# A perceiver block on one core: a gated load order, transposes by DMA in the second phase, and another order near the end

## The edit

It touches four things.

- **Loads.** SP waits until w_xq has landed before it issues x2 and x3.
- **Hidden layer turned by DMA.** For tiles 0 to 5 (`TURNED = T - 2`) the 16 PE transposes and two ACT copies go; SP issues two `dma_start_transpose` (128x1024 bf16, SBUF to SBUF) a tile, each when its half of `hq` is written, after `feed_down` of the tile before. `feed_down` waits for their landing, DVE's next write of `hq` too. The stores of the tiles are issued behind them.
- **b2 by POOL.** POOL adds `row_b2` to the token tile as soon as DVE has written `y_sb` from it (`add_second_bias`), and `add_forward` becomes one DVE instruction that adds the scaled result to the tile.
- **The ending.** In `tail(7)` PE does the first half of `feed_down(5)` between `retention_scores` and `turn_quantised`, and only one quarter of `feed_up(6)` ahead of `turn_retained`, which goes to another bank. Behind `tail(7)` DVE, ACT and PE work in another order; ACT rounds both halves of `h` of tile 6 and the second half of tile 7, and DVE copies the second half of tile 7's `hqT`.

```diff
...
             load_weight(0)
+            staged_ready(sp, 0)
...
             sp.dma_start(row_b1[:, :], b_1.unsqueeze(0).broadcast_to([P, FF])).then_inc(b1_landed, 16)
-            with sp.Fori(0, T) as t:
+            def turn_hidden(t):
+                if later(t):
+                    sp.wait_ge(ffn_projected, t)
+                for half in range(2):
+                    sp.wait_ge(h_ready, 2 * t + 1 + half)
+                    sp.dma_start_transpose(hqT[:, half * FC // 2:(half + 1) * FC // 2, :],
+                                           hq[:, half * FF // 2:(half + 1) * FF // 2]).then_inc(hT_landed[half], 16)
+            def store(t):
                 sp.wait_ge(out_ready, t + 1)
                 sp.dma_start(out[bass.ds(t * P, P), :], X[:, bass.ds(t, 1), :].rearrange("p t d -> p (t d)")).then_inc(stored, 16)
+            for t in range(TURNED):
+                turn_hidden(t)
+                if t:
+                    store(t - 1)
+            with sp.Fori(TURNED - 1, T) as t:
+                store(t)
...
 
-            def turn_retained(t, fed):
+            def turn_retained(t, fed, to=7):
                 if later(fed):
-                    pe.wait_ge(ffn_biased, fed)
+                    pe.wait_ge(out_ready, fed)
                 pe.wait_ge(rT_kept, t + 1)
                 for c in range(C):
-                    last = pe.transpose(bank[7][:, c * P:(c + 1) * P], rT_sb[:, c, :], idf[:, :])
+                    last = pe.transpose(bank[to][:, c * P:(c + 1) * P], rT_sb[:, c, :], idf[:, :])
...
                     if f % (FC // 2) == 0:
-                        pe.wait_ge(hT_kept, 2 * t + 1 + f // (FC // 2))
+                        if isinstance(t, int) and t >= TURNED:
+                            if t == T - 1 and f:
+                                pe.wait_ge(hT_kept_late, 1)
+                            else:
+                                pe.wait_ge(hT_kept, 2 * (t - TURNED) + 1 + f // (FC // 2))
+                        else:
+                            pe.wait_ge(hT_landed[f // (FC // 2)], 16 * t + 16)
...
                 turn_queries_keys(t)
-                if down and more:
-                    turn_hidden(t - 2)
                 project_tokens(t, 3, down)
                 retention_scores(t, down, more)
-                if down and more:
-                    feed_down(t - 2)
+                if down:
+                    feed_down(t - 2, range(FC) if more else range(FC // 2))
                 if more:
                     turn_tokens(t + 1)
                 if back:
                     turn_quantised(t - 1)
                 retain(t)
-                if back:
-                    feed_up(t - 1, (0, 1))
-                turn_retained(t, 0 if not down else t - 1 if more else t - 2)
-                if back:
-                    feed_up(t - 1, (2, 3))
+                if more:
+                    if back:
+                        feed_up(t - 1, (0, 1))
+                    turn_retained(t, t - 1 if down else 0)
+                    if back:
+                        feed_up(t - 1, (2, 3))
+                else:
+                    feed_up(t - 1, (0,))
+                    turn_retained(t, 0, 1)
+                    feed_up(t - 1, (1, 2, 3))
...
 
-            pe.wait_ge(h_biased, 4 * (T - 2) + 2)
-            turn_hidden(T - 3)
-            pe.wait_ge(r_scaled, T)
-            feed_down(T - 3, range(FC // 2))
             turn_gated(T - 1)
             feed_down(T - 3, range(FC // 2, FC))
-            project_gated(T - 1, 1, False)
+            project_gated(T - 1, 0, False)
             turn_hidden(T - 2)
             feed_down(T - 2, range(FC // 2), 2)
             turn_quantised(T - 1)
-            feed_down(T - 2, range(FC // 2, 3 * FC // 4), 2)
             pe.wait_ge(h_biased, 4 * (T - 1))
+            pe.wait_ge(hT_kept, 2)
             feed_up(T - 1, range(4))
-            feed_down(T - 2, range(3 * FC // 4, FC), 2)
+            feed_down(T - 2, range(FC // 2, FC), 2)
             turn_hidden(T - 1)
-            pe.wait_ge(ffn_biased, T - 2)
+            pe.wait_ge(out_ready, T - 2)
...
 
+            def round_hidden(t, half, scales):
+                act.wait_ge(h_step, 4 * t + 4)
+                part = h_sb[:, half * FF // 2:(half + 1) * FF // 2]
+                act.activation(part, part, ACT.Identity, bias=rounding[:, :], scale=scales[:, 2:3]).then_inc(h_rounded_ahead, 1)
             activate_hidden(T - 2, 0)
             activate_hidden(T - 2, 1)
-            keep_hidden(T - 3, 0)
-            keep_hidden(T - 3, 1)
             activate_hidden(T - 2, 2)
+            gated_high(T - 1)
             activate_hidden(T - 2, 3)
-            gated_high(T - 1)
+            round_hidden(T - 2, 0, last_quant)
+            round_hidden(T - 2, 1, last_quant)
             keep_hidden(T - 2, 0)
             keep_hidden(T - 2, 1)
             keep_quantised(T - 1)
             for n in range(4):
                 activate_hidden(T - 1, n)
+            round_hidden(T - 1, 1, h_quant)
             keep_hidden(T - 1, 0)
-            keep_hidden(T - 1, 1)
...
 
+            def add_second_bias(t):
+                pool.wait_ge(y_scaled, t + 1)
+                at = X[:, bass.ds(t, 1), :].rearrange("p t d -> p (t d)")
+                pool.tensor_tensor(at, at, row_b2[:, :], ALU.add).then_inc(b2_added, 1)
             def deviations(t):
 
                 invert_deviation(t_norm, eps_ln, 1, t + 2, t_moments, t_veps, t_rstd, t + 1)
                 invert_deviation(y_norm, eps_ln, 1, t, y_moments, y_veps, y_rstd, t - 1)
                 add_bias(t + 1)
+                add_second_bias(t - 1)
...
             invert_deviation(y_norm, eps_ln, 1, T - 1, y_moments, y_veps, y_rstd, T - 2)
+            add_second_bias(T - 2)
             invert_deviation(r_norm, eps_retention, 1, T, r_moments, r_veps, r_rstd, T - 1)
             invert_deviation(y_norm, eps_ln, 1, T, y_moments, y_veps, y_rstd, T - 1)
+            add_second_bias(T - 1)
...
 
-            def quantise_hidden(t, half, scales=h_quant):
+            def round_hidden(t, half, scales=h_quant):
                 part = slice(half * FF // 2, (half + 1) * FF // 2)
                 dve.tensor_scalar(h_sb[:, part], h_sb[:, part], scales[:, 2:3], ROUND, ALU.mult, ALU.add).then_inc(h_rounded, 1)
-                dve.wait_ge(h_rounded, 2 * t + half + 1)
+            def limit_hidden(t, half, rounded=None):
+                part = slice(half * FF // 2, (half + 1) * FF // 2)
+                dve.wait_ge(*(rounded or (h_rounded, 2 * t + half + 1)))
+                if half == 0 and isinstance(t, int) and t == T - 1:
+                    dve.wait_ge(h_turned, 2)
+                elif half == 0 and later(t):
+                    dve.wait_ge(hT_landed[0], 16 * t)
+                    dve.wait_ge(hT_landed[1], 16 * t)
                 dve.tensor_scalar(hq[:, part], h_sb[:, part], ROUND, QB, ALU.subtract, ALU.min).then_inc(h_ready, 1)
 
-            def scale_retained(t):
+            def scale_retained(t, place=7):
 
                 dve.wait_ge(r_turned, t + 1)
-                moments_of(bank[7][:, :], r_norm, r_stats, r_moments, t + 1, 6)
+                moments_of(bank[place][:, :], r_norm, r_stats, r_moments, t + 1, 6)
                 dve.wait_ge(r_moments, t + 1)
-                dve.scalar_tensor_tensor(out=r_sb[:, :], in0=bank[7][:, :], scalar=r_norm[1][:, 0, 0:1],
+                dve.scalar_tensor_tensor(out=r_sb[:, :], in0=bank[place][:, :], scalar=r_norm[1][:, 0, 0:1],
...
 
-            def add_forward(t, part=h_sb[:, 0:D], scales=h_quant, place=7):
+            def add_forward(t, scales=h_quant, place=7):
 
                 dve.wait_ge(ffn_projected, t + 1)
-                dve.scalar_tensor_tensor(out=part, in0=bank[place][:, :], scalar=scales[:, 3:4],
-                                         in1=row_b2[:, :], op0=ALU.mult, op1=ALU.add).then_inc(ffn_biased, 1)
-                dve.wait_ge(ffn_biased, t + 1)
-                dve.tensor_tensor(tile(t), tile(t), part, ALU.add).then_inc(out_ready, 1)
+                dve.wait_ge(b2_added, t + 1)
+                dve.scalar_tensor_tensor(out=tile(t), in0=bank[place][:, :], scalar=scales[:, 3:4],
+                                         in1=tile(t), op0=ALU.mult, op1=ALU.add).then_inc(out_ready, 1)
...
             bias_hidden(T - 2, 0)
+            scale_retained(T - 1, 1)
             bias_hidden(T - 2, 1)
-            scale_retained(T - 1)
             gate_retained(T - 1)
             bias_hidden(T - 2, 2)
             bias_hidden(T - 2, 3)
-            measure_part(T - 2, 0, 4)
-            measure_part(T - 2, 1, 4)
             gated_low(T - 1)
-            measure_part(T - 2, 2, 4)
-            measure_part(T - 2, 3, 4)
+            for n in range(4):
+                measure_part(T - 2, n, 4)
             scale_hidden(T - 2, 4, 2 * (T - 2) + 4, last_quant)
-            dve.wait_ge(h_turned, 2 * (T - 2))
-            quantise_hidden(T - 2, 0, last_quant)
-            add_retained(T - 1, 1)
```

(43 more changed lines are left out.)

## The program it belongs to

```python
x = x + xattn(layernorm(x), ctx, ctx, mask, ...)      # 16 heads of 32, softmax over 257 keys
x = x + attn(layernorm(x), ...)                       # retention: (Q K^T * decay) V, layernorm, * swish(x Wg), @ Wo
x = x + ffn(layernorm(x), W1, b1, W2, b2)

def bitlinear(x, W, b):                               # used twice in ffn, gelu between
    w_scale = clip(mean(abs(W)), EPS)
    Wq = clip(round(W / w_scale), -1, 1) * w_scale
    x_scale = clip(max(abs(x), axis=-1), EPS)
    xq = clip(round(x * (127 / x_scale)), -128, 127) * (x_scale / 127)
    return einsum("bnd,hd->bnh", xq, Wq) + b
```

## The kernel as it stood

| | us |
|---|---|
| median of 3 runs (759.6 to 760.78) | 759.66 |
| the profiled execution's own time | 759.65 |
| its span | 757.9 |
| PE busy in the span | 718.3 (95%) |
| DVE, ACT, POOL busy | 419.6, 325.7, 187.4 |

### Its profile

One profiled execution on the slowest core, in us unless ns is written; L12 is line 12 of the kernel. 1 busy time (PEld: TensorE's weight loads), 2 busy tenths in 40 slices (PEclk: granted clock), 3 DMA queues, 4 the chain that ended last, 5 costly groups with the idle time before them and its releaser, 6 DMA issues.

```text
span 757.9 us, 18684 instructions
## 1 busy us (share of the span) xinstructions
PE 718.3 (95%) x7449; PEld 585.3 (77%) x7464; DVE 419.6 (55%) x1100; ACT 325.7 (43%) x699; POOL 187.4 (25%) x151
## 2 busy tenths in 40 slices
PE   4999999999999999999999999998979999999875
PEld 1789888888888898888888888786857877776542
DVE  4832333333655435534532333376378998989785
ACT  3425555463443344443434443653134443453232
POOL 2510000002976565564610000001101101111010
PEclk9999999999999999999999999999889999999998
DMA  7242234332231232221112113541000000000000
GB/s 249 91 171 85 95 114 142 106 106 79 92 112 47 79 109 73 75 87 49 45 31 62 31 31 106 206 169 68 1 1 15 0 14 14 0 14 15 1 14 28
DMA packets 33956, 53.63 MB, mean 71 GB/s; under 512 B 2416, under 2 KB 23152, under 8 KB 32656
## 3 DMA queue, kind: packets, MB, share of 16 engines
q1 hardware_dynamic: 29168, 36.05, 14.7%
q0 software_dynamic: 3328, 16.78, 6.4%
q10 hardware_dynamic: 1440, 0.53, 0.3%
HBM read 51.19 MB, written 2.16 MB: 70 GB/s over the span
## 4 chain that ended last, share of the span: by engine, by line
PE 89%; DVE 5%; DMA 2%; issue 2%; ACT 1%; POOL 0%; SPq 0%; POOLq 0%; DVEq 0%; ACTq 0%
PE bank L228 67%; PE bank L565 4%; PE bank L406 4%; PE bank L581 3%; PE bank L420 3%; PE bank L397 3%; DMA stage<-in_w_xq 2%; PE bank L528 1%; DVE s_sb L1240 1%; PE bank L515 1%; PE bank L574 1%; DMA stage<-in_w_xo 1%; PE bank L502 1%; PE bank L537 1%; DVE h_max L1247 0%
## 5 line engine op out<-in xcount | busy, mean ns | idle before, releaser
L228 PE MATMUL bank<-ctx_high,wk_high 128*128 128x258 f32 x512 | 147.5, 288 | 0.3 <-ACT kT L696 0.2
L228 PE MATMUL bank<-ctx_low,wk_high 128*128 128x258 f32 x512 | 144.6, 282 | 0.0
L228 PE MATMUL bank<-ctx_high,wk_low 128*128 128x258 f32 x512 | 144.1, 281 | 0.0
L228 PEld LDWEIGHTS bank<-ctx_high,wk_high 128*128 128x128 f32 x512 | 96.8, 189 | 13.8 <-issue 13.4
L228 PE MATMUL bank<-wv_high,ctx_high 128*128 128x512 f32 x256 | 105.9, 414 | 0.0
L228 PE MATMUL bank<-wv_low,ctx_high 128*128 128x512 f32 x256 | 101.2, 395 | 0.0
L228 PE MATMUL bank<-wv_high,ctx_low 128*128 128x512 f32 x256 | 100.8, 394 | 0.0
L706 ACT ACTIVATE vals<-bank 128x512 f32<-128x512 f32 x64 | 38.2, 598 | 144.2 <-PE bank L228 144.2
L228 PEld LDWEIGHTS bank<-ctx_low,wk_high 128*128 128x128 f32 x512 | 96.7, 189 | 0.0
L228 PEld LDWEIGHTS bank<-ctx_high,wk_low 128*128 128x128 f32 x512 | 96.4, 188 | 0.0
L696 ACT ACTIVATE kT<-bank,bxk 128x257 f32<-128x257 f32 x128 | 60.2, 472 | 57.0 <-PE bank L228 56.7
(11 more groups left out here) (202 smaller groups left out, 1377.7 us busy)
## 6 DMA issues: line engine op xcount, KB each, us to landing
raw<-in_ctx_t SPq DMA_DIRECT2D x32, 514.0 KB, 4.0
stage<-in_w POOLq DMA_DIRECT2D x16, 1024.0 KB, 5.9
X<-in_x SPq DMA_DIRECT2D x4, 512.0 KB, 9.1
v_last<-last_values SPq DMA_DIRECT2D x32, 64.0 KB
out<-X SPq DMA_DIRECT2D x8, 256.0 KB, 2.0
stage<-in_w_xv SPq DMA_DIRECT2D x1, 1024.0 KB, 8.3
stage<-in_w_xq SPq DMA_DIRECT2D x1, 1024.0 KB, 12.0
stage<-in_w_xk SPq DMA_DIRECT2D x1, 1024.0 KB, 5.6
```

The costliest lines, as they stand in the source:

```text
L228: last = pe.matmul(to, left(i, c), right(j, c), start=(c == 0 and i + j == 0), stop=(c == C - 1 and i == 1))
```

## Measured

| | before | after |
|---|---|---|
| median of 8 runs each, us | 759.85 | 755.10 |
| lowest to highest | 757.72 to 765.10 | 751.58 to 756.32 |
| profiled execution, its span | 759.65, 757.9 | 751.58, 749.8 |

The account below looks back on a forecast made before the run. It took the second-phase loop to be bound by a ring of PE's and DVE's halves, equally tight. Loop 0.4, opening 0.3 and ending 2.65 summed to 3.3 us off 759.66: 756.4 us, range 754.4 to 760.4.

Parts of the forecast that it names:

- The loop: Second-phase loop: 0.2 us gained less 0.1 lost a step, 0.4 us in all, counting a 0.1 loss in t=1.
- The ring: Loop step as PE 16.65 us from `retain` to `add_retained`, DVE 9.48, 0.14 back: 26.27, both halves equally tight.
- The 0.2 from `yqT`: Loop: ACT has `yqT` ready before `feed_up`, removing a 0.21 us wait on PE's half; gain 0.2 us a step.
- The 0.1 for POOL's addition: Loop: POOL's b2 addition slows DVE operations beside it, taken as 0.1 us a step, bounds 0 to 0.95.
- The DMA transposes: Loop: the two transposes a tile on SP's queue land in 4 us, bounds 2 to 7.2, in time for `feed_down`.
- the deadline of 7.7 us: Loop: the first half's transpose may land until 7.7 us after its half of `hq` is ready without delaying `feed_down`.
- Rival (c): Loop, at `feed_down`: DMA transposes land too late, half 1 by 5.0 us, giving about 786 us; chance 0.07.
- The opening: Start of the kernel: holding back x2 and x3 lets w_xq land sooner, gain 0.3 us, ends 0 and 1.5.
- The ending: Last tiles: `yq(7)` 1.9 us earlier and the last `add_forward` 0.75 shorter, gain 2.65 us, ends 0.8 and 3.5.
- rival (a): Ending: PE stands 3.3 us before `turn_hidden(6)`, the clock falls, `feed_down(6)` loses 1.7 us: 758.1 us; chance 0.12.
- Rival (b): Loop, t=1 and last tile: POOL's addition holds the quantiser's small steps, 5.5 us lost, 762.2 us; chance 0.13.
- Rival (d): Ending: the new order only trades waits; fused `add_forward` and the loop's gain remain, 758.2 us; chance 0.08.

Follow-up runs that it names:

- e1: The kernel before, unchanged, measured again beside the changed kernel: 758.76 us.
- e12: e7 with the b2 addition back on DVE (two operations in `add_forward`, none on POOL): 750.96 us.
- e7: The changed kernel with unused matmuls filling PE's gaps in tiles 0 and 1 and in the ending: 748.35 us.
- e11: e7 with each pair of DMA transposes issued again once the first pair has landed, `feed_down` waiting for the second: 749.70 us.
- e5: The kernel before with unused matmuls filling PE's gaps in tiles 0 and 1 and in the ending: 751.08 us.
- e8: e7 without SP's wait for w_xq ahead of the second half of x: 748.20 us.
- e2: The changed kernel as it stands, measured again beside e1: 754.52 us.
- e9: e7 with POOL's addition of `row_bo` to the next tile moved behind the retention norm, away from `y_sb`: 747.11 us.
- e13: e7 with POOL's addition of `row_bo` to the next tile moved beside `decay_scores`: 743.76 us.

## Looking back

### Where the forecast held and where it failed

**The loop: held, in size partly by luck.** 0.1 a step was forecast, 0.12 measured, with `retain` waiting 0.77 for `s_sb` (forecast about 1). The ring is as described: `add_retained` starts 16.63 us after `retain` (16.65 before), and DVE's half takes 9.48 in both. But the 0.1 came from another term than the forecast's. The 0.2 from `yqT` isn't there: the row is a wait of the weight load, while PE itself was never idle (e1), and r_stats starts 3.39 us after `retain`, as before (3.40). The 0.1 for POOL's addition was no cost (e12: same step). What is won is that `retain` follows `decay_scores` by 0.06 (657.14 to 657.20 in e7) instead of 0.16; the forecast took 0.14 for it from the last tile, and so found 0.02 us of slack where there was 0.1. The new waits of `limit_hidden`, put at nothing because their DMAs have landed, cost DVE 0.16 us in the loop: the first write of `hq` starts 0.20 after its input instead of 0.04 (the last section says why). They lie ahead of `add_retained`, which PE still releases at the same place, so the step isn't longer for them.

**The DMA transposes: held.** Landing after 3.1 to 3.4 us, where 4 was taken; the deadline of 7.7 us stood the test of e11. The Trainium skill's 1309 ns ("VectorE: DVE Perf Modes", section "The three transpose paths") isn't a rate: two transposes of eight such blocks each were issued within 2.62 us, and each landed 3.2 us after its issue. Rival (c) falls.

**The opening: 0 to 0.4, forecast 0.3.** The Trainium skill's rule ("DMA: Bandwidth & Descriptors", section "Queues, rings and completion order") gave 0; the times of e5 to e8 agree with it, the landings in the traces (0.4 sooner by the medians) lie between it and the 1.5 by the bytes. Which of the two is right isn't settled. x2 and x3 landed at 17.38 and 18.71 in after, in time for DVE (forecast near 18.6 and 19.6; 14.9 + 4.4 is 19.3).

**The ending: the step that failed.** Forecast 2.65 us, measured 3.3 in the two profiled executions and 3.9 by the medians: 1.6 of work (39.84 to 38.20, e5 to e7) and the 2.3 that it loses less at 1.2 GHz. By stages, from the table of the ending (us gained; measured is of the two profiled executions):

| stage | forecast | measured | of it work (e5 to e7) |
|---|---|---|---|
| to `yq(7)` | 1.9 | 2.44 | 0.86 |
| `yq(7)` to `feed_down(7)` | 0 | -1.49 | 0.12 |
| from there to DVE's last operation | 0.75 | 2.45 | 0.79 |
| the last store | 0 | -0.10 | -0.13 |

The first row was nearly right, its clock included: r_stats came 2.36 earlier (forecast 2.3), 1.58 of it because `retain` and what follows ran at full clock; DVE's list from there to `yq` was taken 0.4 longer and came out 0.08 shorter. The sum then held the clock of everything behind `yq(7)` the same before and after, though the earlier trace rows had shown it at 0.50 in the ending, and that is where it failed. The last `feed_down` went from 5.34 to 3.69 us, which the sum had at nothing. And half of rival (a) came true inside the forecast: after `project_gated(7)` PE stood 3.12 us, the clock fell (0.50 from 727 to 729 us), and `feed_down(6)` cost 1.26 more ahead of `turn_quantised(7)`; the 1.7 us for it were near. One clock loss was traded for others, 2.3 us smaller in all. I had priced the loss that would come, as a rival, and of those that would go only the one at `retain(7)`.

**The sum.** 0.6 for the loop with t=1 (forecast 0.4), 0 to 0.4 for the opening, 3.9 for the ending: 4.5 to 4.9, against 4.2 and 5.5 in the two measurements and 3.3 forecast. The low end of the range, 754.4, was drawn from the ending's 3.5, which had no term for the clock of the last stage; the ratio puts the time at 754.1, the median at 755.1. Rival (b) fell: the small steps kept their 0.15 to 0.20 us. Rival (d) fell: at full clock `yq(7)` still comes 0.86 earlier.

Why a stretch at 1.2 GHz before the last `feed_down` is longer in the old ending (clock 0.50 from 745 to 751 us) than in the new one (740 to 743) no run here shows; PE had stood 4.56 us ahead of `turn_hidden(7)` before, 3.70 after.

### What to carry to other kernels

When an engine loses work inside a loop, first look for the engine whose half of the ring is as long: here 0.89 us a step taken from TensorE (busy 26.28 in e1, 25.39 in e2) gave 0.12, and 0.91 once VectorE's half was shortened by moving one GpSimd addition. In a stage with gaps on TensorE, list every row that runs at 1.2 GHz before and price its going as well as a new one's coming; unused matmuls in the gaps (751.08 against 758.66 for the kernel before, ratio 0.9891) both measure this and win it.

### What the runs showed of the hardware

GpSimd's addition of two SBUF tiles holds up some VectorE operations and others not at all. Held: `y_sb`, scalars on one SBUF tile (1.50 instead of 0.55), and `r_sb`, two SBUF tiles (1.35 instead of 0.74). Not held: the reduction of `y_sb` (0.69 beside the b2 addition), and operations with one operand in PSUM, `bias_hidden` (0.74 in e9) and `decay_scores` (2.48 in e13). The held ones end 0.29 and 0.55 us after GpSimd's addition does.

The Trainium skill ("SBUF — State Buffer", section "SBUF: two separate sides") says that the two engines share a port pair, which goes for a whole instruction to whichever starts first, a GpSimd operation or a VectorE one in a two-port mode or with two SBUF inputs. These rows agree with it; that `y_sb` runs in a two-port mode no run here shows, and the rounding, an operation of the same kind, met only the last 0.21 us of the b2 addition and stayed at 0.50.

Two waits on DMAs that landed long ago cost VectorE 0.16 us a step in the loop, and nothing outside it. In the loop the first write of `hq` starts 0.20 us after its input; for tile 5, whose `tail(7)` stands behind the loop and has the same two waits, it starts 0.03 after it. The loop's waits compare with a value worked out from the loop's counter, tile 5's with constants, and in the loop the trace has a register operation of VectorE's sequencer at the wait's line, which it doesn't have for tile 5. The two rows, of tiles 4 and 5 in the changed kernel:

```profile
672.02 0.69 DVE L1301 TENSOR_SCALAR hq<-h_sb 128x1024 bf16<-128x1024 f32 x1 [0.20 <-DVE h_sb L1291]
...
698.02 0.70 DVE L1301 TENSOR_SCALAR hq<-h_sb 128x1024 bf16<-128x1024 f32 x1
```
